# A two-layer mixture-of-experts network on eight cores: token-choice experts by gathered tiles of 128 rows instead of all experts over all tokens

### What is the reference?

```python
def _L1_ffn_ref(x, shared_up, shared_down, routed_up, routed_down, router_w):
    H, F, E_SHARED, E_ROUTED, K = (128, 512, 1, 8, 2)
    def _expert(x, w_up, w_down):
        h = jax.nn.gelu(jnp.einsum('bsh,hf->bsf', x, w_up), approximate=False)
        return jnp.einsum('bsf,fh->bsh', h, w_down)
    ...
    probs = jax.nn.softmax(jnp.einsum('bsh,he->bse', x, router_w), axis=-1)
    top_k_prob, top_k_idx = jax.lax.top_k(probs, K)
    onehot = jax.nn.one_hot(top_k_idx, E_ROUTED, dtype=x.dtype)
    gates = jnp.einsum('bsk,bske->bse', top_k_prob, onehot)
    for e in range(E_ROUTED):
        y = _expert(x, routed_up[e], routed_down[e])
        routed_out = routed_out + gates[..., e:e + 1] * y
    return shared_out + routed_out + x
x = x + 0.5 * _L1_ffn_ref(_layernorm(x, axis=-1), ...)
```

### Which lines change?

In d and f the shared expert is computed as before. For the routed ones the kernel now counts, with products by triangular and all-ones matrices, how many tokens chose each expert, gives each (token, place) pair a slot in a list that is sorted by expert, each expert's part filled up to whole tiles of 128 (at most 16 + 7 = 23 tiles), and turns the list into indices with 16 more products. The normalized rows are written to memory. For each of 23 tiles GpSimd gathers 128 rows by an indirect DMA; TensorE turns them; VectorE reads the tile's expert number into a register and copies that expert's up and down weights (128x1024 fp32) into a staging buffer; TensorE makes 4 plain fp32 products up, ScalarE the GELU over 128x512, TensorE 4 products down; ScalarE stores the result and GpSimd scatters its rows to memory. After all 23, both rows of each token are read back, multiplied by their gates and added to x. All routed weights stay on chip as plain fp32, without hi and lo parts. In stage d GpSimd's preparation of the next stage (`pool_late`) now stands ahead of its first gather and no longer waits for the gates. Cut to its core:

```diff
+PLACES = 2
+NT = PLACES * TILES + E - 1
+RT = NT + 1
+ROUTE = {}
+for _name, _width in (("slot", P), ("first", RT), ("before", E * E), ("full", TILES), ("numbers", 2 * PLACES * TILES), ("spare", RT)):
+    ROUTE[_name] = slice(sum(v.stop - v.start for v in ROUTE.values()), sum(v.stop - v.start for v in ROUTE.values()) + _width)
+ROUTE_W = ROUTE["spare"].stop
+
...
-def token_choice(nc, tag, T, router, S, gate_rows, first_time, pool_late=None, loads=(), store=None, known=0):
+def token_choice(nc, tag, T, router, S, xn_rows, y_rows, first_time, pool_late=None, loads=(), late=None, store=None, known=0):
...
+    GATHER, STAGE, XT, YS = 4, 3, 2, 4
...
+        by_expert, at, pos = n.sb("by_expert", [P, E, E]), n.sb("at", [P, TILES, E]), n.sb("pos", [P, 3, PLACES * TILES], I32)
+        in_tile, of_tile = n.sb("in_tile", [P, PLACES * TILES, P], F32R), n.sb("of_tile", [P, PLACES * TILES, RT])
+        number = n.sb("number", [P, PLACES * TILES, 2, RT], F32R)
+        later, expert, empty = n.sb("later", [P, RT, E - 1]), n.sb("expert", [P, RT], I32), n.sb("empty", [P, RT])
+        home, source = n.sb("home", [P, RT], I32), n.sb("source", [P, RT], I32)
+        xg = [n.sb(f"xg{b}", [P, D]) for b in range(GATHER)]
+        xgT = [n.sb(f"xgT{b}", [P, P]) for b in range(XT)]
+        stage = [n.sb(f"stage{b}", [P, 2, F]) for b in range(STAGE)]
+        hr = [n.sb(f"hr{b}", [P, F]) for b in range(2)]
+        ys = [n.sb(f"ys{b}", [P, D]) for b in range(YS)]
...
+            def load_routed(e):
+                up, down = S["routed_weights"][e]
+                sp.dma_start(S["routed"][:, e, 0, :], up).then_inc(S["s_routed"], 16)
+                sp.dma_start(S["routed"][:, e, 1, :].rearrange("p (c d) -> p c d", c=FC), down).then_inc(S["s_routed"], 16)
+
+            for dst, src, done in loads:
+                sp.dma_start(dst, src).then_inc(done, 16)
+            for e in range(E // 2 if first_time else 0):
+                load_routed(e)
+            for u in range(UNITS):
+                sp.wait_ge(s_xn, u + 1)
+                sp.dma_start(xn_rows[u * UT * P:(u + 1) * UT * P, :].rearrange("(t p) d -> p t d", p=P), xn[:, tiles(u), :]).then_inc(s_rows, 16)
+            for e in range(E // 2, E if first_time else 0):
+                load_routed(e)
+            if late is not None:
+                for dst, src, done in late[0]:
                     sp.dma_start(dst, src).then_inc(done, 16)
+            for b in range(YS):
+                sp.wait_ge(s_ys[b], 16 * len(range(b, NT, YS)))
+            for i in range(UNITS):
+                sp.dma_start(yb[:, tiles(i), :, :].rearrange("p t k d -> p t (k d)"),
+                             y_rows[i * UT * P * PLACES:(i + 1) * UT * P * PLACES, :].rearrange("(t p k) d -> p t (k d)", p=P, k=PLACES)).then_inc(s_yb[i], 16)
+            if late is not None:
+                sp.wait_ge(late[1], late[2])
             if store is not None:
 
                 for i in range(UNITS):
...
         @block.gpsimd
         def _(pool):
+            def gather(j):
+                if j >= GATHER:
+                    pool.wait_ge(s_gT, j - GATHER + 1)
+                pool.indirect_dma_start(xg[j % GATHER][:, :], None, xn_rows[:, :], bass.IndirectOffsetOnAxis(source[:, j:j + 1], 0)).then_inc(s_xg[j % GATHER], 16)
+
+            def scatter(j):
+                pool.wait_ge(s_yst, j + 1)
+                pool.indirect_dma_start(y_rows[:, :], bass.IndirectOffsetOnAxis(home[:, j:j + 1], 0), ys[j % YS][:, :], None).then_inc(s_ys[j % YS], 16)
+
             for u in range(known, UNITS):
                 layernorm_rstd(pool, T, tmp, s_var, s_rstd, tiles(u), u - known)
             if pool_late:
-
-                pool.wait_ge(s_gated[1], 1)
                 pool_late(pool)
+            pool.wait_ge(s_rows, 16 * UNITS)
+            pool.wait_ge(s_idx, 1)
+            for j in range(GATHER - 1):
+                gather(j)
+            for j in range(NT):
+                if j + GATHER - 1 < NT:
+                    gather(j + GATHER - 1)
+                scatter(j)
 
...
+            def count_tokens():
+
+                stack = T["count"]
+                pe.wait_ge(s_both, 1)
+                pe.matmul(ps_cnt[:, :, :], stack[:, 0, :], both[:, :, :], start=True, stop=False, skip_group_check=True)
+                for t in range(TILES):
+                    ins = pe.matmul(ps_cnt[:, t + 1:, :], stack[:, 1, :], both[:, t, :].unsqueeze(1).to_broadcast([P, TILES - t, E]), start=False, stop=t == TILES - 1, skip_group_check=True)
+                ins.then_inc(s_cnt, 1)
+
+            def number_slots():
+
+                pe.wait_ge(s_number, 1)
+                for place in range(PLACES):
+                    pe.wait_ge(s_in_tile, place + 1)
+                    for t in range(TILES):
+                        k = place * TILES + t
+                        ins = pe.matmul(ps_no, in_tile[:, k, :], number[:, k, :, :], start=k == 0, stop=k == PLACES * TILES - 1)
+                ins.then_inc(s_no, 1)
+
+            def turn_rows(j):
+                pe.wait_ge(s_xg[j % GATHER], 16 * (j // GATHER + 1))
+                if j >= 2:
+                    pe.wait_ge(s_xgT, j - 1)
+                pe.transpose(ps_g[:, j % 2, 0:P], xg[j % GATHER][:, :], ident[:, :]).then_inc(s_gT, 1)
+
+            def up(j):
+                pe.wait_ge(s_xgT, j + 1)
+                pe.wait_ge(s_stage, j + 1)
+                if j >= 2:
+                    pe.wait_ge(s_hr, j - 1)
+                for c in range(FC):
+                    ins = pe.matmul(ps_h[:, j % 2, c * P:(c + 1) * P], stage[j % STAGE][:, 0, c * P:(c + 1) * P], xgT[j % XT][:, :], start=True, stop=True)
+                ins.then_inc(s_hup, 1)
+
+            def down(j):
+                pe.wait_ge(s_hr, j + 1)
+                if j >= 2:
+                    pe.wait_ge(s_yst, j - 1)
+                for c in range(FC):
+                    ins = pe.matmul(ps_h[:, 2 + j % 2, 0:D], hr[j % 2][:, c * P:(c + 1) * P], stage[j % STAGE][:, 1, c * D:(c + 1) * D], start=c == 0, stop=c == FC - 1)
+                ins.then_inc(s_yr, 1)
 
             keep_warm(pe, T, ps_h[:, 0, :], 12)
...
-                if m >= 1:
-                    down(m - 1)
-            for i in range(UNITS):
-                pe.wait_ge(s_yT, i + 1)
-                pe.wait_ge(s_gated[1], NU - SHARED)
-                for t in range(UT):
-                    ins = pe.transpose(ps_g[:, i, t * P:(t + 1) * P], h[i][:, 0, t * P:(t + 1) * P], ident[:, :])
-                ins.then_inc(s_back, 1)
+            shared_up(0)
+            shared_up(1)
+            count_tokens()
+            shared_down(0)
+            number_slots()
+            shared_down(1)
+            turn_rows(0)
+            for j in range(NT + 1):
+                if j < NT:
+                    up(j)
+                if j + 1 < NT:
+                    turn_rows(j + 1)
+                if j:
+                    down(j - 1)
+                if j in (1, 2):
+                    turn_back(j - 1)
 
...
+            def store_shared(i):
+                act.wait_ge(s_down, i + 1)
+                act.wait_ge(s_lo[0], i + 1)
+                act.wait_ge(s_lo[1], i + 1)
+                act.activation(h[i][:, 0, :], ps_y[:, i, :], ACT.Copy).then_inc(s_yT, 1)
+
+            def routed_gelu(j):
+                act.wait_ge(s_hup, j + 1)
+                if j >= 2:
+                    act.wait_ge(s_yr, j - 1)
+                act.activation(hr[j % 2][:, :], ps_h[:, j % 2, :], ACT.Gelu).then_inc(s_hr, 1)
+
+            def store_routed(j):
+                act.wait_ge(s_yr, j + 1)
+                if j >= YS:
+                    act.wait_ge(s_ys[j % YS], 16 * (j // YS))
+                act.activation(ys[j % YS][:, :], ps_h[:, 2 + j % 2, 0:D], ACT.Copy).then_inc(s_yst, 1)
...
+            act.activation(logits[:, :, :], logits[:, :, :], ACT.Exp).then_inc(s_out, 1)
             for i in range(UNITS):
-                act.wait_ge(s_down, NU - UNITS + i + 1)
-                act.activation(h[i][:, 0, :], ps_y[:, i, :], ACT.Copy).then_inc(s_yT, 1)
+                gelu(i)
+                round_h(i)
+            store_shared(0)
+            for j in range(NT + 1):
+                if j < NT:
+                    routed_gelu(j)
+                if j == 0:
+                    store_shared(1)
+                if j:
+                    store_routed(j - 1)
 
...
+            def place_tokens():
+
+                if first_time:
+                    dve.wait_ge(S["s_route"], 16)
+                dve.wait_ge(s_cnt, 1)
+                total = ps_cnt[:, TILES, :]
+                chain(dve.tensor_tensor(full[:, :, :], bcast(total, TILES), route_[:, ROUTE["full"]].unsqueeze(1).to_broadcast([P, E, TILES]), ALU.is_gt))
+                chain(dve.tensor_reduce(count[:, :], full[:, :, :], AX.X, ALU.add))
+                chain(dve.tensor_tensor(by_expert[:, :, :], count[:, :].unsqueeze(1).to_broadcast([P, E, E]),
```

(134 more changed lines are left out.)

211 lines of the change are left out of this document (59 added, 152 removed).

### What does the profiler show before the change?

The page is one execution under the profiler, slowest core; times in us unless marked ns, Lnnn a source line. Parts: engine busy times, 40 slices in busy tenths (PEclk is TensorE's granted clock), DMA queues, the critical chain, the costliest instruction groups (busy, mean ns, idle before and its releaser), DMA issues. The chain is left out here.

```text
span 632.1 us, 10024 instructions; the slowest of 8 cores (626.0 to 632.1 us)
## 1 busy us (share of the span) xinstructions
PE 555.3 (88%) x3544; PEld 459.1 (73%) x3544; DVE 461.7 (73%) x1122; ACT 371.7 (59%) x560; POOL 155.7 (25%) x146
## 2 busy tenths in 40 slices
PE   4399987999857998889999987999997959999996
PEld 3298866777636998667888856888876847888884
DVE  3859857777547386869999967676873476988885
ACT  2269525777622575577787834666654318777774
POOL 4686854010042344100000865101000120000000
PEclk9989969999976799798999999999999979999999
DMA  7421201111000000145633000100100001111111
GB/s 181 123 67 39 63 2 33 26 27 36 1 0 1 1 2 2 33 103 137 130 84 111 20 0 17 35 18 22 31 2 1 1 1 52 52 59 41 33 35 34
DMA packets 27943, 26.18 MB, mean 41 GB/s; under 512 B 4095, under 2 KB 21139, under 8 KB 27894
## 3 DMA queue, kind: packets, MB, share of 16 engines
q1 hardware_dynamic: 27894, 25.54, 15.1%
HBM read 21.27 MB, written 0.59 MB: 35 GB/s over the span
## 5 line engine op out<-in xcount | busy, mean ns | idle before, releaser
L668 DVE CUSTOM_DVE_ANT_0 ec_sums<-ec_ps_s,k_within 128x256 f32<-128x256 f32 x128 | 48.3, 421 | 20.9 <-PE ec_ps_s L849 20.4
L1035 ACT ACTIVATE ec_pT<-ec_ps_t 128x512 f32<-128x512 f32 x64 | 38.2, 599 | 31.3 <-PE ec_ps_t L871 30.3
L662 DVE TENSOR_REDUCE b_mx<-b_ps_s 128x2 f32<-128x512 f32 x64 | 43.2, 687 | 18.1 <-PE b_ps_s L849 18.0
L1035 ACT ACTIVATE b_pT<-b_ps_t 128x512 f32<-128x512 f32 x64 | 37.9, 598 | 20.7 <-PE b_ps_t L862 20.0
L432 ACT ACTIVATE f_h<-f_ps_h 128x1024 f32<-128x1024 f32 x36 | 36.8, 1028 | 17.9 <-PE f_ps_h L261 17.9
L432 ACT ACTIVATE d_h<-d_ps_h 128x1024 f32<-128x1024 f32 x36 | 36.6, 1027 | 15.4 <-PE d_ps_h L261 15.4
L442 ACT ACTIVATE d_hh<-d_h 128x1024 fp32r<-128x1024 f32 x36 | 37.2, 1057 | 7.1 <-DVE d_h L487 7.0
L442 ACT ACTIVATE f_hh<-f_h 128x1024 fp32r<-128x1024 f32 x36 | 38.0, 1062 | 5.0 <-DVE f_h L487 4.8
L862 PE MATMUL b_ps_t<-b_qm,b_kz 128*128 128x256 f32 x128 | 36.0, 317 | 3.5 <-DVE b_qm L676 2.2
L496 DVE TENSOR_TENSOR f_hl<-f_h,f_hh 128x1024 fp32r<-128x1024 f32 x32 | 38.8, 1222 | 0.1
L496 DVE TENSOR_TENSOR d_hl<-d_h,d_hh 128x1024 fp32r<-128x1024 f32 x32 | 37.9, 1221 | 0.3
(11 more groups left out here) (545 smaller groups left out, 1726.8 us busy)
## 6 DMA issues: line engine op xcount, KB each, us to landing
k_rawstack<-in_L_ffn_w SPq DMA_DIRECT2D x12, 256.0 KB, 3.5
k_rawstack<-in_L_ffn_routed_up SPq DMA_DIRECT2D x8, 256.0 KB, 2.8
k_rawstack<-in_L_ffn_routed_down SPq DMA_DIRECT2D x8, 256.0 KB, 3.2
d_gates_wide<-gate_rows SPq DMA_DIRECT2D x8, 256.0 KB, 5.2
d_xT<-gate_rows SPq DMA_DIRECT2D x8, 256.0 KB, 3.7
f_gates_wide<-gate_rows SPq DMA_DIRECT2D x8, 256.0 KB, 3.5
f_xT<-gate_rows SPq DMA_DIRECT2D x8, 256.0 KB, 3.4
b_kz<-b_ks SPq DMA_DIRECT2D x28, 64.0 KB, 2.0
```

The source lines that it names most:

```text
L662: ins = dve.tensor_reduce(mx[:, u, :], ps_s[:, head % 2, :, :], AX.X, ALU.max)
L668: ins = dve.tensor_tensor_reduce(sums[:, head % 2, c, :], ps_s[:, head % 2, c, :], dist["within"][:, c, :], 1.0, LOWEST, ALU.add, ALU.max, ...
L1035: act.activation(pT[:, head % (QUADS * HG), :, :], ps_t[:, head % 2, :, :], ACT.Exp, scale=SM_SCALE).then_inc(sem["probs"], 1)
```

### What were the times without the change?

| | us |
|---|---|
| device time, median of 3 runs | 634.65 (634.16 to 634.75) |
| span of the profiled execution, slowest core | 632.1 |
| PE busy | 555.3 (88%) |
| DVE busy | 461.7 (73%) |
| ACT busy | 371.7 (59%) |
| POOL busy | 155.7 (25%) |

### What happened to the run time?

The edit cost 2.2% of the run time.

The changed kernel takes 648.68 us (median of 4, 644.34 to 651.67) against 634.4 us (633.79 to 634.75): ratio 1.0223, 95% interval 1.0183 to 1.0263. The profiled execution spans 646.5 us on its slowest core, 632.1 us before. In some executions the cores of one die run longer at a lower granted clock; the ratios leave such executions out.

The account below looks back on a forecast made before the run. TensorE was taken to bound both expert loops before; after, a stage was 33 us fixed plus 78 for 23 tiles, 111 against about 113. Delay in d, VectorE's copies and clock push it above: 650 us, 605 to 705.

Parts of the forecast that it names:

- That loop: Tiles of d and f: gather, landing, turning, down, store and scatter recur every two tiles, about 6.8 us, 3.4 a tile.
- The price of the indirect transfer: GpSimd in each tile: two indirect transfers, estimated at 1.3 to 1.6 us of GpSimd each; no row priced one.
- The landing: After each gather in the tile loop: gathered rows take 2 us to land before TensorE turns them.
- The fixed parts: Each stage outside its tiles: about 17 us for the slots, 4 until the first tile, 12 of tail; 33 us.
- three pushes: On the nearly even stage sum: the delay in d, VectorE's copies and a falling granted clock push the time above it.
- the delay in the first stage: Head of d: GpSimd's preparation ahead of the gathers delays them about 5 us more.
- The step that failed: Head of d: GpSimd's preparation, 23 us long, stands ahead of the gathers and delays them about 5 us more.
- The clock: TensorE in the tile loops: the granted clock may fall when TensorE idles in every tile; no size given.
- VectorE's copies: VectorE in each tile: copies of 1,024 elements and a register read push the time up; no size given.
- The other side: Tile loop: an indirect transfer holds GpSimd 1 us only and lands fast, tile 2.7 us, kernel 605 us; chance of faster 0.33.

### Why was the prediction right: the removed products came back as a loop through memory, closed every two tiles?

The forecast was slower, 650 us (605 to 705); measured were 648.7 us against 634.4 before.

**Main cause.** At full clock TensorE goes through a tile of 128 rows in 1.9 us where nothing holds it (seen in the kernel with eight gather buffers), yet a tile takes 3.29 us in the second token-choice stage and 3.48 in the first. With four gather buffers, the gather of a tile stands on GpSimd behind the scatter of four tiles before it, while TensorE turns a tile's rows ahead of the down products of two tiles before. So scatter, gather, landing, turning, down products and store recur every two tiles. That loop was given as 6.8 us a round, 3.4 us a tile, and this step was right: in the second stage's chain seven rounds took 6.45 to 7.53 us, 7.06 on average, and four more tiles of the 18 came 2.5 us apart, straight along GpSimd's queue, which makes the 3.3 us. Shown by taking the loop away: with eight gather buffers in place of four, and nothing else changed, TensorE's wait for gathered rows in the second stage's loop fell from 19.3 to 0.3 us on the slowest core and the kernel took 630.6 us, 18 us less; on the cores of one die a tile took 2.5 to 2.6 us, what two indirect transfers of GpSimd cost.

**The price of the indirect transfer** was estimated at 1.3 to 1.6 us of GpSimd; it is 0.97 us (median of 23 gathers) and 0.27 us until the next can start, 1.24 together. The estimate leaned on 1.03 us as GpSimd's smallest arithmetic, though a cast of the same trace takes 0.40. The landing, given as 2 us, took 2.0 on average (gather and landing 2.99 in the seven rounds). The sum of the round held because two errors met, and that was luck: the two transfers took 2.1 us together in place of 2.6 to 3.2, while the down products took 1.57 us where the forecast had 1.16, and pauses between the steps, which it did not name, 0.8. The Trainium skill, "DMA: Bandwidth & Descriptors", section "Latency and other measured facts", puts the first byte of a transfer that GpSimd issues at about 1 us and calls it the cost of making the descriptors. The 0.97 us for which GpSimd is held is of that size.

**The fixed parts.** 21 us from the shared expert's first product to the first routed one were forecast for the second stage, 21.9 measured; 12 us of tail, 11.6 and 11.7 measured. So 33.6 us of the second stage's 109.2 pass without a routed product; before it was the shared expert's two steps of eighteen, some 12 us.

**Where the 14 us come from.** The forecast's terms alone came to 111 us a stage against "about 113" before, so to no loss; its 650 us rests on three pushes, of which only one, the delay in the first stage, had a price (5 us). Before, the first stage took 111.0 us in fact. The change makes it 121.8: 9.1 us more than the forecast's 21 in the head, and 2.0 more than its 78 in the tiles. The second stage's 112.6 are 2.9 more than before, and the attention between the stages, whose work did not change, takes 1.9 more. So the direction hung on the first stage's head, whose delay was named with another cause, and the size of 650 us was not worked out: that it came so near the measured time is luck.

**The step that failed** is "in d the preparation on GpSimd, 23 us long, now stands ahead of the gathers and delays them about 5 us more". The first stage's head is 30.1 us, 8.2 longer than the second's, so a delay was there and larger, but its cause was another. The preparation takes 11.1 us in its new place, and with it moved behind the scatters the head stayed 31.5 us and the kernel took 649.4 us. What also has to be there for the first tile are all the routed weights, 4 MB that before were loaded expert by expert during the products: VectorE's first staging copy, which waits for them, started 28.0 us after the shared expert's first product, and the first gathered rows, which came through the same traffic, were turned after 29.2. With the preparation and its loads behind the weights the head fell to 26.0 us. The kernel did not gain by it (650.4 us), since the preparation now lengthened the stage's tail from 11.7 to 15.5 us. The other 4 us of the head were not taken apart; there the first gather still had TensorE waiting 4.3 us for its rows.

**The clock** was named as a push upwards without a price. It did fall on the slowest core, to a mean of 0.90 and 0.93 of the 2.4 GHz in the loops, 0.98 and 1.00 before; eight records of products take 1.91 us at the lower level and 1.06 at the full one. But it does not hold the tiles. On a core of the other die the second loop ran at 1.00 and a tile took 3.10 us; with filler products ahead of each turning it took the same 3.10 us there. On the slowest core with fillers the loop also ran at 1.00, a tile took 3.20 us, and the kernel 647.1 us. In the first stage's loop, at 0.96 with the fillers, a tile took 3.29 us, against 3.48 at 0.90 on the slowest core without them, so there up to 0.2 us may be the clock's. That the clock falls because TensorE waits is not shown: the core of the other die waited 21.3 us for rows in its second loop and kept 1.00.

**VectorE's copies** were also named as a push. 128x1024 fp32 takes 0.70 us and its wait ends well ahead of the turning; in the change as it is they do not hold TensorE (its waits for VectorE's results are 1.2 us in the second loop). They cost a little by another way: a transfer that GpSimd starts while such a copy runs takes longer, 1.09 to 1.32 us in place of 0.97 to 0.99 for five of the 46 of the second stage.

**The other side**, 605 us if GpSimd were held for 1 us only and rows landed fast, made a tile 2.7 us: GpSimd is held for 1 us, the rows landed in the 2 us that the forecast had, and the kernel was slower all the same. A tile of 2.5 to 2.6 us came only with more gather buffers, on one die.

**What stays open.** With eight gather buffers one die's cores span 604 to 611 us and the other's 624 to 630. On the longer die ScalarE and VectorE start single operations 1 to 3 us after the end of the products that they wait for, and both start together where both wait for TensorE. The change as it is has it too: in the second loop all 46 operations of ScalarE that wait for products start 0.04 us after them on each core of one die, on the slowest core ten of them 0.6 to 1.5 us after. Three of the seven rounds above hold such a delay, about 1 us each, and count it as down products. Reading the expert number into a register is not the cause: without it, each tile taking a fixed expert's weights, the kernel took 633.6 us and the distance was there, on the other die. The profile's own record differs in the same way: with eight buffers each core of the longer die has 5,229 to 5,349 semaphore events on record, of the shorter 6,270 to 6,281. Whether the recording has a part in the delays or suffers from the same cause, nothing run here tells, and who released whom is less certain on these cores.

### What carries over to other kernels?

Before a queue is given gathers and scatters in turn, write down which scatter each gather stands behind and what that scatter waits for: if the chain closes over the same few tiles, its whole latency, landing included, is paid once per round, and busy shares (here TensorE 0.71 and GpSimd 0.56 of the second stage's loop) do not show it. More buffers are the cheap cure, and the floor is then the queue's own time for both transfers. Sorting by expert computed 2,944 rows in place of 8,192 here, but a head that works out the order and a tail that brings the rows back, together 33 us a stage, have to be earned first.

### What did the runs show of the hardware?

- An indirect transfer of 128 rows of 512 bytes holds GpSimd 0.97 us for a gather (0.94 to 1.44) and 0.99 for a scatter (0.97 to 1.51), medians of 23.
- Which of the two starts first decides whether a VectorE copy of 128x1024 fp32 costs an indirect transfer anything. A copy that starts and ends inside a scatter's issue does not lengthen it (0.99 us each time, 31 times on core 5). A transfer that starts while the copy runs, 0.05 us or more after it began and 0.1 us or more ahead of its end, takes as long as the copy still has to go and 0.81 to 0.96 us more, and so does one that starts during the operation with two inputs below (60 transfers, on cores 0 and 5 with four and with eight gather buffers). The timelines, stages f and d:

```profile
579.31 0.99 POOL L364 DMA_INDIRECT y_rows<-f_ys,f_home  x1 [0.27 <-issue]
579.42 0.69 DVE L611 COPY f_stage<-k_routed 128x1024 f32 x1 [0.81 <-issue]
...
593.04 0.69 DVE L611 COPY f_stage<-k_routed 128x1024 f32 x1 [1.19 <-PE f_ps_h L459]
593.28 1.32 POOL L364 DMA_INDIRECT y_rows<-f_ys,f_home  x1 [0.27 <-issue]
...
302.79 1.21 DVE L658 SCALAR_TENSOR_TENSOR k_x<-d_xn,k_x 128x1024 f32<-128x1024 f32 x1
303.42 1.44 POOL L360 DMA_INDIRECT d_xg<-xn_rows,d_source  x1 [0.27 <-issue]
```

  The copy at 593.04 had 0.46 us to go when the scatter began, which took 1.32; the operation at 302.79 had 0.59, and the gather took 1.44. The Trainium skill, "SBUF — State Buffer", section "SBUF: two separate sides", says that such a copy locks GpSimd out of the port pair so that it can't write descriptors. The trace agrees for transfers that start during the copy; the other way round, both the copy's 0.69 us and the scatter's 0.99 stay as they are.
- The load of the distance scale, one word for each of 128 partitions, kept SyncE's queue for 11.3 us from 256.1 on, ahead of the routed weights, and for 11.8 us where it was moved behind them.
- Reading a number into VectorE's register costs 0.7 us ahead of the copy that uses it (0.77 against 0.04 us).
- A gather issued during the weight loads is slow: issued at 285.8 in d, its rows were turned at 291.5, 5.7 us later, against 2.9 us for the first gather of f; issued 4 us earlier in the stage, with the preparation behind it, it took 8.4.
